# A written-out graph loop, another store queue and a reordered setup in a four-layer graph network

## The edit

Every engine's loop over the graphs is written out, so that each wait is on a constant, and the counting increments that stood beside waits on registers are gone. Stores are issued by the sync queue (the last graph's in four pieces) and not by ScalarE's. x of the first graph is loaded first, in quarters; ScalarE's queue loads the weights that the setup needs. The deviations of the first graph are taken in batches of two, two and four blocks (`rstds_first`). The setup's products stand between the transposes (`FIRST_PE`), the `t_product`s take the halves of the nodes in another order, and GpSimd alone splits the other weights. The low part of the adjacency is taken by VectorE, no longer by GpSimd. The low right-hand sides lose their two last columns, which were zero. The last graph skips the norm, the transposes and the `t_product`s of a graph to come. The buffers move to make room.

```diff
-FIRST_ACT = "N0 N1 N2 H0 H1 N3 H2 N4 H3 N5 H4 N6 H5 N7 H6 H7"
+FIRST_PE = "M0 M1 T0 T1 a0 T2 b0 T3 c0 T4 a1 T5 b1 t0 t1 T6 c1 T7 o0 t2 t3"
+FIRST_ACT = "N0 N1 N2 H0 H1 N3 H2 N4 H3 N5 H4 N6 H5 N7 t0 H6 t1 H7 t2 t3"
+FIRST_DVE = "S0 S1 S2 S3 S4 S5 S6 S7 B0 H0 H1 M0 H2 M1 H3 H4 H5 C0 t0 H6 t1 H7 V0 t2 t3"
...
-        x = sb("x", [P, NB, D])
+        x = at("x", [P, NB, D], F32, 108 * KB)
         r_hi = [sb(f"r{k}_hi", [P, NB, RW], F32R) for k in range(2)]
-        r_lo = [sb(f"r{k}_lo", [P, NB, RW], F32R) for k in range(2)]
+        r_lo = [sb("r0_lo", [P, NB, D], F32R), at("r1_lo", [P, NB, D], F32R, 116 * KB)]
...
-                sp.sem_inc(passed_sp, 1)
...
-                load_x(i + 1 if more else i)
+
+
+                if more:
+                    load_x(i + 1)
...
+                for j, end in ((0, 4), (4, 8)) if more else ((0, 4), (4, 6), (6, 7), (7, 8)):
+                    store(i, j, end)
+
+            def store(i, j, end):
+
+                sp.wait_ge(out_done, i * NB + end)
+                sp.dma_start(out_d[i].rearrange("(j p) d -> p j d", p=P)[:, j:end],
+                             x[:, j:end]).then_inc(stored, 16)
+
+            for k in range(4):
+                sp.dma_start(x_in[:, 2 * k:2 * k + 2],
+                             x_d[0].rearrange("(j p) d -> p j d", p=P)[:, 2 * k:2 * k + 2]).then_inc(x_first[k], 16)
+            for s in range(2):
+                load_adj(0, s)
...
-            with sp.Fori(0, B - 1) as i:
-                graph(i, True)
-            graph(B - 1, False)
+            for i in range(B):
+                graph(i, i + 1 < B)
+            sp.wait_ge(stored, 16 * (1 + 2 * (B - 1) + 4))
...
-            def split_adj(i, v):
-                mb, n = pair(v)
-                pool.wait_ge(ahi_done, i * NV + v + 1)
-                gp.tensor_tensor(a_lo[:, mb, n], adj_in[:, v % 2], a_hi[:, mb, n].bitcast(F32),
-                                 ALU.subtract).then_inc(alo_done, 1)
...
-            for j in range(NB):
-                rstds(0, 0, j)
+            def rstds_first(k):
+
+                n = slice(k.start, k.stop)
+                count = k.stop - k.start
+                pool.wait_ge(mv_done, k.stop)
+                gp.tensor_scalar(ve[:, n], mv[:, n, 1], LN_EPS, 1.0, ALU.add, ALU.mult).then_inc(ve_done, count)
+                gp.tensor_scalar(neg[:, n], mv[:, n, 0], -1.0, 1.0, ALU.mult, ALU.mult).then_inc(neg_done, count)
+                pool.wait_ge(ve_done, k.stop)
+                gp.tensor_tensor(rstd[:, n], ve[:, n], minus_half[:].broadcast_to([P, count]),
+                                 ALU.pow).then_inc(rstd_done, count)
+                pool.wait_ge(neg_done, k.stop)
+                pool.wait_ge(rstd_done, k.stop)
+                gp.tensor_tensor(nmr[:, n], neg[:, n], rstd[:, n], ALU.mult).then_inc(nmr_done, count)
+
+            rstds_first(range(0, 2))
+            rstds_first(range(2, 4))
+            rstds_first(range(4, 8))
...
+                if k == 0:
+                    pool.wait_ge(wv_loaded, 16)
+                elif k == 1:
+                    pool.wait_ge(w_more_loaded, 16 * N_W_MORE)
+                link(gp.tensor_copy(hi[:, :, 0:width], raw[:]))
                 link(gp.tensor_tensor(lo[:, :, 0:width], raw[:], hi[:, :, 0:width].bitcast(F32), ALU.subtract))
...
-            with pool.Fori(0, B) as i:
+            pool.wait_ge(bv_loaded, 16)
+            for i in range(B):
                 for v in range(NV):
-                    split_adj(i, v)
...
+            for dst, src, loaded in (
+                (wk_raw[:], halves(Wk_d), qk_loaded), (wq_raw[:], halves(Wq_d), qk_loaded),
+                (wv_raw[:], halves(WvT_d), wv_loaded), (bq_raw[:], bq_d, w_loaded), (bk_raw[:], bk_d, w_loaded),
+                (wv3_raw[:], halves(wv3T_d), w_loaded), (bv3_raw[:], bv3_d, w_loaded), (aw_raw[:], aw_d, w_loaded),
+                (ab_raw[:], ab_d.partition_broadcast(P), w_loaded),
+                (bv_row[:], bv_d.partition_broadcast(P), bv_loaded),
+            ):
+                act.dma_start(dst, src).then_inc(loaded, 16)
...
-                db, c = v // 2, v % 2
+                db, c = v % 2, v // 2
+                if (i, l, v) == (0, 0, 0):
+                    act.wait_ge(setup_v, SETUP_T)
...
-            act.wait_ge(w_more_loaded, 16 * N_W_MORE)
-            for (hi, lo), raw in WEIGHTS:
-                sc.copy(hi[:, :, 0:raw.shape[2]], raw[:]).then_inc(setup_a, 1)
-            act.wait_ge(setup_v, SETUP_T)
-            for v in range(4):
-                t_split(0, 0, v)
-
             act.wait_ge(setup_v, SETUP_V)
-            with act.Fori(0, B) as i:
+            for i in range(B):
...
-                    steps[what](i, NEXT, int(j))
-                for c in range(2):
-                    act.wait_ge(out_done, i * NB + (c + 1) * BPC)
-                    act.dma_start(out_d[bass.ds(i, 1)].rearrange("b (c j p) d -> c p (b j) d", c=2, p=P)[c],
-                                  x[:, c * BPC:(c + 1) * BPC]).then_inc(stored, 16)
-            act.wait_ge(stored, 16 + 32 * B)
+                    if what == "K" or i + 1 < B:
+                        steps[what](i, NEXT, int(j))
...
+                if l == 0:
+                    dve.wait_ge(x_first[j // 2], 16)
...
+            def split_adj(i, v):
+                mb, n = pair(v)
+                if (i, v) == (0, 0):
+                    dve.wait_ge(setup_p, SETUP_WV)
+                dve.wait_ge(ahi_done, i * NV + v + 1)
+                ve_.tensor_tensor(a_lo[:, mb, n], adj_in[:, v % 2], a_hi[:, mb, n].bitcast(F32),
+                                  ALU.subtract).then_inc(alo_done, 1)
...
-            with dve.Fori(0, B) as i:
+            for i in range(B):
...
+                    if t % 2 == 1:
+                        split_adj(i, t // 2)
...
+                    if what in "SHt" and i + 1 == B:
+                        continue
...
+            def m_product(fb):
+                pe.wait_ge(qk_loaded, 16 * N_QK)
                 for ob in range(FB):
-
-                    mm(ps[:, fb, 0:D], wk_raw[:, ob, blk(fb)], wq_raw[:, ob], start=ob == 0, stop=ob == 1)
-                for w, vec, col in ((wk_raw, bq_raw[:].unsqueeze(1), 0), (wq_raw, bk_raw[:].unsqueeze(1), 1),
-                                    (wv3_raw, aw_raw[:], 2)):
-                    for ob in range(FB):
-                        mm(ps[:, 2 + fb, col:col + vec.shape[1]], w[:, ob, blk(fb)], vec[:, :, ob],
-                           start=ob == 0 and col == 0, stop=ob == 1, skip_group_check=True)
-            pe.wait_ge(setup_p, 3)
-            for ob in range(FB):
-                last = mm(ps[:, 4, 0:2], ones[:], bb[:, :, ob], start=ob == 0, stop=ob == 1)
-            last.then_inc(setup_pe, 1)
+                    last = mm(ps[:, fb, 0:D], wk_raw[:, ob, blk(fb)], wq_raw[:, ob], start=ob == 0, stop=ob == 1)
+                if fb == FB - 1:
+                    last.then_inc(setup_pe, 1)
...
-                mm(out, a_hi_, b_lo, start=False, stop=False)
+                mm(out[:, 0:b_lo.shape[-1]], a_hi_, b_lo, start=False, stop=False)
...
-                             r_hi[k][:, m, 0:width], r_lo[k][:, m, 0:width], m == 0, m == NB - 1)
+                             r_hi[k][:, m, 0:width], r_lo[k][:, m, 0:D], m == 0, m == NB - 1)
...
-                                 r_hi[0][:, m], r_lo[0][:, m], m == 0, m == NB - 1)
+                                 r_hi[0][:, m], r_lo[0][:, m, 0:D], m == 0, m == NB - 1)
...
+                    if l == NEXT and i + 1 == B and what in "Tt":
+                        continue
...
-                db, c = v // 2, v % 2
-                pe.wait_ge(htlo_done, i * LNS + l * NB + NB)
+                db, c = v % 2, v // 2
+                if (i, l, v) == (0, 0, 0):
+                    pe.wait_ge(setup_v, SETUP_M)
+                pe.wait_ge(htlo_done, i * LNS + l * NB + (BPC * (c + 1) if l == 0 else NB))
...
-            for j in range(NB):
-                tr(0, 0, j)
-            pe.wait_ge(setup_v, SETUP_T)
-            for v in range(4):
-                t_product(0, 0, v)
-            pe.wait_ge(setup_p, 3 + 1)
-            with pe.Fori(0, B) as i:
+            for what, j in FIRST_PE.split():
+                j = int(j)
+                if what == "M":
+                    m_product(j)
+                elif what == "T":
+                    tr(0, 0, j)
+                elif what == "t":
+                    t_product(0, 0, j)
+                elif what == "o":
+                    bias_sums()
+                else:
+                    column("abc".index(what), j)
+            for i in range(B):
```

More of the change, by code:

```diff
@@ L103, in gnn_program @@
         base = -(-nc.sbuf_base // 32) * 32
-        sb("slab", [P, 108 * KB // 4])
+        sb("slab", [P, 124 * KB // 4])
         def at(name, shape, dt, off):
@@ L129, in gnn_program @@
         wv_raw = at("wv_raw", [P, FB, D], F32, 32 * KB)
-        w1_raw = at("w1_raw", [P, FB, D], F32, 34 * KB)
```

(143 more changed lines are left out.)

19 lines of the change are left out of this document (1 added, 18 removed).

## The program it belongs to

```python
L0: q, k, v = h @ Wq.T + bq, h @ Wk.T + bk, h @ Wv.T + bv
    w = adj * exp(q @ k.T);  x += (w / w.sum(2)) @ v
L1: x += (adj @ h) @ w1
L2: x += relu(concat(h, adj @ h / max(adj.sum(-1), 1e-6)) @ W.T)
L3: T = adj * exp(leaky_relu(sj[:, None, :] + si[:, :, None] + ab))   # sj, si from h @ Wv3
    T = T / (T.sum(-1) + 1e-12)
    x += relu(h @ Wk0 + T @ h @ Wk1 + T @ T @ h @ Wk2 + bk.sum(0))
```

## Baseline

| what | value |
|---|---|
| time, median of 3 | 1676.3 us |
| profiled execution, its own time | 1677.33 us |
| its span | 1675.5 us |
| TensorE busy | 1586.9 us (95%), 11212 products |
| VectorE busy | 1051.8 us (63%) |
| ScalarE busy | 799.8 us (48%) |
| GpSimd busy | 601.7 us (36%) |
| chain that ended last | TensorE 71%, VectorE 12%, issue 7%, ScalarE 4%, GpSimd 4% |

### Profiler output for the unedited kernel

One profiled execution on the slowest core, in us unless ns is written; L12 is line 12 of the kernel. 1 busy time (PEld: TensorE's weight loads), 2 busy tenths in 40 slices (PEclk: granted clock), 3 DMA queues, 4 the chain that ended last, 5 costly groups with the idle time before them and its releaser, 6 DMA issues.

```text
span 1675.5 us, 33394 instructions
## 1 busy us (share of the span) xinstructions
PE 1586.9 (95%) x11212; PEld 1466.9 (88%) x11212; DVE 1051.8 (63%) x2443; ACT 799.8 (48%) x1674; POOL 601.7 (36%) x982
## 2 busy tenths in 40 slices
PE   6999989999899998999989999899998999999998
PEld 5799988989889897898978989789897898989988
DVE  4755846558565586646856477563875548655485
ACT  4543735347353463535535364353744437344373
POOL 4633136322362233522335223451235421344213
PEclk9999999999999999999999999999999999989999
DMA  3210312103111021110211111220112202122020
GB/s 126 76 52 1 102 33 71 52 1 102 40 64 51 3 99 53 51 51 26 76 57 49 49 39 63 65 81 9 63 39 78 76 1 76 39 71 70 1 77 26
DMA packets 55998, 90.55 MB, mean 54 GB/s; under 512 B 3328, under 2 KB 22400, under 8 KB 55808
## 3 DMA queue, kind: packets, MB, share of 16 engines
q1 hardware_dynamic: 47360, 79.71, 14.1%
q10 hardware_dynamic: 8448, 8.39, 1.5%
HBM read 79.70 MB, written 8.39 MB: 53 GB/s over the span
## 4 chain that ended last, share of the span: by engine, by line
PE 71%; DVE 12%; issue 7%; ACT 4%; POOL 4%; DMA 0%; DVEq 0%; SPq 0%; POOLq 0%; ACTq 0%
PE ps L803 24%; PE ps L805 22%; PE ps L804 22%; PE ps L813 3%; DVE p_lo L687 3%; POOL rstd L345 2%; DVE p_work L683 2%; ACT p_work L465 1%; DVE bn L578 1%; POOL ve L343 1%; DVE u L638 1%; DVE x L641 1%; DVE x L619 1%; DVE terms L656 1%; ACT r L434 1%
## 5 line engine op out<-in xcount | busy, mean ns | idle before, releaser
L803 PE MATMUL ps<-r_hi,a_hi 128*128 128x256 f32 (+1 forms) x2048 | 588.9, 288 | 3.6 <-DVE a_lo L709 2.0
L804 PE MATMUL ps<-r_lo,a_hi 128*128 128x256 f32 (+1 forms) x2048 | 576.7, 282 | 0.0
L805 PE MATMUL ps<-r_hi,a_lo 128*128 128x256 f32 (+1 forms) x2048 | 576.5, 282 | 0.0
L803 PEld LDWEIGHTS ps<-r_hi,a_hi 128*128 128x128 f32 x2048 | 386.3, 189 | 14.7 <-ACT si L474 3.9
L804 PEld LDWEIGHTS ps<-r_lo,a_hi 128*128 128x128 f32 x2048 | 387.0, 189 | 3.7
L805 PEld LDWEIGHTS ps<-r_hi,a_lo 128*128 128x128 f32 x2048 | 386.7, 189 | 0.0
L343 POOL TENSOR_SCALAR ve<-mv 128x1 f32<-128x1 f32 x264 | 63.8, 242 | 709.3 <-DVE mv L581 698.2
L354 POOL TENSOR_TENSOR a_lo<-adj_in,a_hi 128x1024 fp32r<-128x1024 f32 x64 | 156.5, 2445 | 264.3 <-ACT a_hi L442 264.3
L416 ACT ACTIVATE h<-x,nmr,rstd 128x256 f32<-128x256 f32 x192 | 116.2, 605 | 234.0 <-POOL nmr L348 234.0
L585 DVE TENSOR_TENSOR ht_lo<-ps,ht_hi 128x256 fp32r<-128x256 f32 x264 | 110.7, 419 | 162.6 <-ACT ht_hi L421 162.5
L683 DVE TENSOR_TENSOR p_work<-p_work,adj_in 128x512 f32<-128x512 f32 x128 | 115.9, 906 | 116.8 <-ACT p_work L465 116.2
(11 more groups left out here) (122 smaller groups left out, 3364.9 us busy)
## 6 DMA issues: line engine op xcount, KB each, us to landing
adj_in<-adjT_dram SPq DMA_DIRECT2D x128, 512.0 KB, 3.7
x_in<-x_dram SPq DMA_DIRECT2D x9, 1024.0 KB, 5.4
out_dram<-x ACTq DMA_DIRECT2D x16, 512.0 KB, 3.3
wk_raw<-wk_dram SPq DMA_DIRECT2D x2, 256.0 KB, 6.4
w_raw<-w_dram SPq DMA_DIRECT2D x1, 512.0 KB, 9.4
wk_raw<-wk_dram SPq DMA_DIRECT2D x1, 512.0 KB, 9.9
bk_raw<-bk_dram SPq DMA_DIRECT2D x1, 384.0 KB, 10.8
wq_raw<-wq_dram SPq DMA_DIRECT2D x1, 256.0 KB, 2.9
```

The lines of the kernel that those rows point to most:

```text
L803: mm(out, a_hi_, b_hi, start=first, stop=False)
L804: mm(out, a_hi_, b_lo, start=False, stop=False)
L805: return mm(out, a_lo_, b_hi, start=False, stop=last)
```

## Timing with the edit

Change in run time: -4.9%.

The changed kernel takes 1595.15 us (median of 4 runs, 1592.01 to 1595.68), the kernel before 1676.68 us beside it: ratio 0.9514, 95% interval 0.9498 to 0.9529, 81.5 us less.

A forecast was written before the change was run, and what follows sets the result against it. The prediction took TensorE to bound the kernel, with only its pauses and slow stretches to be had. Its terms summed as 51 + 14 + 7 + 11 + 1 = 84 us, so 1592 us, range 1574 to 1610.

The forecast's parts named there:

- The pauses at the jump and the slow clock behind them: Between two graphs, where the loop jumps back: written out, pauses and slow stretch go; seven ends times 7.3 us, 51 us.
- The clock term: Behind the jump: granted clock averages 0.93 over 14 us and 0.94 over 40 us, costing about 3.4 us more.
- The setup: Before the first score product: its start moves from 36.59 us to 22 to 23 us by reordering, 14 us.
- The end: Last graph: no preparation of a graph that doesn't exist (5.5 us of products) and a smaller last store; together 7 us.
- The score stage: Subtraction of 128x1024 leaves GpSimd for VectorE, which has slack; TensorE waits 25.3 us for p_lo there; 11 us back.
- The narrower low products: The r_lo products lose 2 columns of 258, about 1 us over 1,536 of them.
- The forecast of how it could be slower: Pauses come from a graph's start and stay (only 21 us pay); VectorE holds up score steps, 35 us: 1690 us; slower 0.04.

## Afterwards

### Why the prediction was right in its sum and wrong in two of its terms

The main cause of the 81.5 us is the loop over the graphs. With the loop alone written out the kernel before took 1632.26 us, 43.4 us less; without the six counting increments that stood beside the waits, 1619.79 us, another 12.5 us. Giving the low part of the adjacency back to GpSimd cost the changed kernel 15.3 us. The 10 us that are left are the last graph, the end and the setup: against the kernel with loop and increments gone, the rest of the last graph is 7.1 us shorter, the end 1.3 us and the setup 1.9 us, by the timeline.

The prediction was 1592 us in a range of 1574 to 1610 us; measured were 1595.15 us. Point by point:

- **The pauses at the jump and the slow clock behind them, 51 us: right in cause, too high in one part.** TensorE's two pauses between two graphs are gone with the loop alone written out. They had been taken as 2.67 and 1.26 us, 27.5 us over seven jumps; all of them in the trace of before add up to 29.1 us. Whether the jump itself or the waits on registers made them is open, as both went with the loop. The clock term was mis-sized. It took 3.4 us from one jump and multiplied by seven, 23.8 us; in that trace the lower level (1.2 GHz) stands behind three of seven jumps, and a graph with it took 205.5 and 206.2 us against 204.4 to 204.8 without, some 1 to 2 us. It costs less than its share since the second pause was shorter where the level was low (0.3 to 1.3 us against 1.8 to 2.1). With the loop written out a graph takes 198.8 us, so even a graph at the full level gained 5.6 us or more where its pauses are 4.5 to 4.9; what the loop cost beside pauses and clock is not shown. The Trainium skill ("TensorE: Matmul & The Clock Gate", section "HAM oscillation — how this bites in real kernels") tells that idle gaps between bursts of products bring the slower clock back; its example is a longer wait than either pause here. By that the written-out loop should keep the full level, and the trace agrees (0.93 with the pauses and 1.00 without, over the same 14 us), but only in part, since behind four of the seven jumps the level stayed up in spite of them.
- **The increments: not in the sum at all.** The prediction names the branch and the waits on registers and gives the increments no price. Three of the six sit in the chain from the statistics of a block to its norm: 2.50 us with them, 1.96 us without. TensorE waits for that chain at two places of each graph, and the part of a graph behind the score stage is 1.1 us shorter, some 9 of the 12.5 us; the other 3 lie in the score stage, and what held it there is not shown.
- **The setup, 14 us: the step that failed, about 2 us measured.** "The first score product at 22 to 23 us" was drawn from the new order of the lists and not from the chain of waits. It started at 33.78 us instead of 36.59, and in a kernel with the very same setup (the changed one with only the low part of the adjacency given back to GpSimd) at 37.11, so even the 2 us are not sure. Three things held it. The small loads had landed by 13.1 us (the last took 8.1 us, 3.3 us in the kernel before), since 3 MB of large ones were under way beside them; with the large ones issued only after the small ones had landed, the last took 5.1 us and was in by 10.1. The Trainium skill ("DMA: Bandwidth & Descriptors", section "Issuing engines are not separate DMA queues") says that transfers from several issuing engines interleave on the same DMA engines; the 8.1 and 5.1 us agree. Then ScalarE waited 5.4 us for a small product of two columns that stood behind two of the four t products (nodes by the combined weight, six matmuls each), which let TensorE wait 2.9 us. And about half of the matmuls of the t products stood 0.43 us apart instead of 0.23, at the lower level of the clock (0.82 on average from 24.00 to 33.70 us). With the large loads held back and that small product put ahead, the pause is 1.6 us and the score starts at 27.45 us, still later than the forecast.
- **The end, 7 us: right.** The last graph's part behind its score stage and the end are 8.4 us shorter than in the kernel that only lost its loop and the increments.
- **The score stage, 11 us back for a subtraction that VectorE takes over: right, though too low: 15.3 us measured.** The subtraction costs VectorE 64 x 1.22 = 78 us, but its two operations of each score step, the product with the adjacency (p_work) and the low part of its result (p_lo), fall from 919 and 955 ns to 694 and 684, 128 x 0.50 = 64 us, and each low part of the adjacency takes 1.22 us where GpSimd took 2.46. TensorE's waits for p_lo fall from 24.8 to 11.2 us. The Trainium skill ("SBUF — State Buffer", section "Who interferes with whom") has a VectorE instruction with two inputs in SBUF contend with a GpSimd instruction that reads SBUF. By that these two would shorten once GpSimd's subtraction is gone, and the trace agrees.
- **The narrower low products, 1 us:** no run isolates them.

The forecast of how it could be slower, pauses that stay and a subtraction that holds up VectorE, didn't come: the pauses went with the loop, and TensorE's waits for p_lo went from 25.3 to 11.2 us. The sum was right by luck: the setup gave 12 us less than forecast and the loop 8 less, while the increments gave 12.5 us that were not in it, the score stage 4 more and the end 1 more.

One gain hung on another. In the loop the moved subtraction gave 5.3 us, in the written-out program 15.3. In the loop it took only 8.3 us off TensorE's waits for p_lo (25.3 to 17.0), in the written-out program 13.6; and in the one trace of each the lower clock stood behind all seven jumps of the loop with it, behind three without it. That moving the subtraction brought the lower clock is argued from this and not shown: single runs of the kernel before had mean clocks from 0.986 to 0.998, those with the subtraction moved 0.985 to 0.995.

### What to carry to other kernels

Price the end of a loop from the first instruction behind the jump: its idle time with no releaser, the clock behind it, and every counting instruction that only the loop needs, for here such instructions, standing between dependent ones, lengthened a chain by 0.54 us each time. A new order of a setup is worth what its chain of waits gives, not what the list of its work suggests: look which small transfer lands last and which product stands behind longer ones. And before a rate is multiplied by a count, look whether all cases are like the one measured.

### What the runs showed that was not expected

- Counting increments between dependent small instructions: taking six of them out of the program text gave 12.5 us of 1632 (statistics to norm 2.50 to 1.96 us).
- Making one stage faster went with a lower clock elsewhere: with the subtraction moved inside the loop the granted clock averaged 0.76 over 14 us at one jump, the median of the run means was 0.9875 (0.991 before), and the time went with them from 1661.93 us at 0.995 to 1673.81 us at 0.985. The ranges of the means overlap (0.985 to 0.995, and 0.986 to 0.998 before), so the cause is open.
- A pause and a slow clock were not additive: behind the three jumps with the lower level the second pause was 0.3 to 1.3 us, behind the four without it 1.8 to 2.1 us.
- A load of 0.5 KB took 8.1 and 9.7 us to land when it was issued beside the large ones, 5.1 and 5.0 us with the large ones held back (two traces each).
